# Graph attention layers: the low part of the features, the spread product and the gather's index copy change places in their engines' orders

### Which function is being tuned?

```python
def gat_conv(x, src, dst, W, a_src, a_dst, bias):
    n = x.shape[0]
    h = (x @ W).reshape(n, H, C)                       # H = 4, C = 256
    al_s = jnp.einsum('nhc,hc->nh', h, a_src)
    al_d = jnp.einsum('nhc,hc->nh', h, a_dst)
    e = jax.nn.leaky_relu(al_s[src] + al_d[dst], NEG_SLOPE)
    emax = jax.ops.segment_max(e, dst, num_segments=n)
    w = jnp.exp(e - emax[dst])
    denom = jax.ops.segment_sum(w, dst, num_segments=n)
    alpha = w / denom[dst]
    out = jax.ops.segment_sum(h[src] * alpha[:, :, None], dst, num_segments=n)
    return out.reshape(n, H * C) + bias
...
h = jax.nn.relu(gat_conv(x, src, dst, W1, a_src1, a_dst1, b1))
h = jax.nn.relu(gat_conv(h, src, dst, W2, a_src2, a_dst2, b2))
return h @ Wfc + bfc
```

### What does the change do?

On GpSimd, the copy of the next gather's indices moves ahead of the wait for the aggregation, behind a new wait for the earlier gather that read the same index column. On VectorE, `first_low(i)` moves ahead of `prepare(i + 2)` and of the reads of the base offsets. On TensorE, `spread(i + 2)` moves behind the first three matmuls of the item's product (one 128-row chunk of the features, three combinations of high and low parts).

```diff
@@ gpsimd, loop over items @@
                 second_low(i, p)
+
+                wait_apart(e, gathered[1 - p], it * 16 + (16, 32)[p], S["pool_apart"])
+                index(i + 3, 1 - p)
                 wait_apart(e, S["c_done"], i + 2, S["pool_apart"])
-                index(i + 3, 1 - p)
                 gather(i + 3, 1 - p)
                 others(i + 3)
@@ vector, loop over items @@
+                first_low(i, p)
                 prepare(i + 2, it + 1, p)
                 base = [base[1] if p else base_of(e, i + 1), base_of(e, i + 2)]
-                first_low(i, p)
                 softmax_exponents(i + 2, it + 1, p, base[1])
@@ tensor, loop over items @@
                 turn_alpha(i + 1)
-                spread(i + 2)
                 e.wait_ge(S["first_ready"], i + 2)
                 e.wait_ge(S["h0_taken"], i + 1)
...
                 early = (0, 1, 2) if first else (0, 1)
-                product(out, p, early, c0, c1)
+                product(out, p, early[:1], c0, c1)
+                spread(i + 2)
+                product(out, p, early[1:], c0, c1)
                 aggregate(i + 1, 1 - p)
```

### What did one profiled run look like?

How to read it: one execution, slowest core, us unless ns; L and a number is a source line. 1 busy time by engine, 2 the same in 40 slices (tenths; PEclk the granted TensorE clock), 3 DMA queues, 4 the chain that set the end, 5 groups by cost and what they waited for, 6 DMA issues and landing times. The chain is left out here.

```text
span 4144.9 us, 76792 instructions
## 1 busy us (share of the span) xinstructions
PE 3755.7 (91%) x20508; PEld 3151.0 (76%) x20508; DVE 2543.4 (61%) x7400; ACT 2116.1 (51%) x5215; POOL 1192.6 (29%) x1524
## 2 busy tenths in 40 slices
PE   2799999999659999999999688888995999999997
PEld 1599999999659999999999566666664677777775
DVE  9654444454565555555555477777774676777675
ACT  0466666666434444444444466666663444444442
POOL 0333330000132222222222233333332444444442
PEclk9999999999879999999999799999998999999998
DMA  1133333323212222222222222222223333333321
GB/s 63 57 114 112 109 113 115 114 112 115 100 57 85 86 88 80 88 86 86 88 82 86 88 97 96 94 97 96 92 97 110 122 111 111 116 116 111 111 101 39
DMA packets 224349, 398.12 MB, mean 96 GB/s; under 512 B 32794, under 2 KB 114842, under 8 KB 224314
## 3 DMA queue, kind: packets, MB, share of 16 engines
q1 hardware_dynamic: 177306, 271.66, 19.2%
q10 hardware_dynamic: 25184, 84.56, 5.2%
q0 software_dynamic: 21824, 41.50, 3.4%
HBM read 253.23 MB, written 167.66 MB: 102 GB/s over the span
## 5 line engine op out<-in xcount | busy, mean ns | idle before, releaser
L1255 PE MATMUL ps_h<-w_next,features_t_parts 128*128 128x346 f32 (+2 forms) x7680 | 1518.9, 347 | 74.1 <-DVE features_t_parts L1136 74.1
L1255 PEld LDWEIGHTS ps_h<-w_next,features_t_parts 128*128 128x128 f32 x7680 | 1246.7, 189 | 200.3 <-issue 91.4
L1064 ACT ACTIVATE features_t<-ps_t,bias_c 128x128 f32<-128x128 f32 x1296 | 370.7, 369 | 338.6 <-PE ps_t L1249 331.8
L1008 POOL TENSOR_TENSOR features_t_parts<-features_t,features_t_parts 128x512 fp32r<-128x512 f32 x160 | 206.0, 1288 | 1015.4 <-ACT features_t_parts L1071 1015.4
L707 PE MATMUL ps_h<-w,x_norm_t 128*128 128x346 f32 x2844 | 466.6, 321 | 1.6 <-DVE x_norm_t L628 1.6
L707 PEld LDWEIGHTS ps_h<-w,x_norm_t 128*128 128x128 f32 x2844 | 458.2, 189 | 8.4 <-issue 1.9
L1050 ACT ACTIVATE weights_steep<-ps_b,exponent_shifts 128x64 f32<-128x64 f32 x656 | 215.2, 328 | 407.9 <-DVE exponents L1156 407.9
L1181 DVE SCALAR_TENSOR_TENSOR state<-state,base_scale,ps_a 128x256 f32<-128x256 f32 x648 | 267.8, 476 | 44.2 <-PE ps_a L1241 43.7
L1143 DVE TENSOR_REDUCE edge_max<-ps_b 128x4 f32<-128x256 f32 x164 | 69.2, 422 | 326.4 <-PE ps_b L1225 326.4
L1899 PE MATMUL ps_rot<-g_xn_t,wq 128*128 128x512 f32 x960 | 248.6, 410 | 12.3 <-DMA g_xn_t<-x_norm_t_parts 12.3
L628 DVE TENSOR_TENSOR x_norm_t<-ps_h,x_norm_t 128x512 fp32r<-128x512 f32 x79 | 54.7, 692 | 308.0 <-ACT x_norm_t L559 308.0
(11 more groups left out here) (354 smaller groups left out, 6338.7 us busy)
## 6 DMA issues: line engine op xcount, KB each, us to landing
state<-h_table SPq DMA_DIRECT2D x166, 520.0 KB, 3.6
h_table<-next_rows SPq DMA_DIRECT2D x80, 520.0 KB, 2.7
h_table<-h_rows ACTq DMA_DIRECT2D x79, 520.0 KB, 2.7
g_xn_t<-x_norm_t_parts SPq DMA_DIRECT2D x80, 512.0 KB, 5.9
x_norm_t_parts<-x_norm_t ACTq DMA_DIRECT2D x79, 512.0 KB, 3.5
gnn_out<-next_rows SPq DMA_DIRECT2D x80, 256.0 KB, 2.0
x_rows<-in_x_dram SPq DMA_DIRECT2D x78, 256.0 KB, 2.6
g_x_sum<-in_x_dram SPq DMA_DIRECT2D x39, 512.0 KB, 3.8
```

What stands on the lines that cost most here:

```text
L1008: e.tensor_tensor(ft[:, p, 1, D:HC], ff[:, 1, :], ft[:, p, 0, D:HC].bitcast(f32), ALU.subtract).then_inc(S["second_ready"], 1)
L1064: last = e.activation(ff[:, j, b * P:(b + 1) * P], pst[:, b * P:(b + 1) * P], ACT.Relu, bias=bcol[:, 4 * j + b:4 * j + b + 1])
L1255: last = e.matmul(out, ft[:, p, a, k * P:(k + 1) * P], w[:, b, k, c0:c1], start=(k == 0 and n == 0), stop=(k == KH - 1 and n == 2))
```

### How long did it take before?

| what | value |
|---|---|
| time, median of 3 runs | 4150.14 us (4142.32 to 4151.56) |
| the profiled execution, and its span | 4146.5 us, 4144.9 us |
| TensorE busy over the span | 3755.7 us (91%) |
| VectorE busy | 2543.4 us (61%) |
| ScalarE busy | 2116.1 us (51%) |
| GpSimd busy | 1192.6 us (29%) |
| first and last spread product (both layers) | 1175.5 us, 3122.6 us |
| spread products, both layers | 164 |

### What happened to the run time?

Change in run time: -1.2%.

| kernel | median (runs) | ratio, 95% interval |
|---|---|---|
| before | 4148.46 us (4142.32 to 4151.56, 4) | |
| changed | 4099.02 us (4097.78 to 4102.41, 4) | 0.9884 [0.9867, 0.9901] |

The change makes the kernel 49.4 us faster (4148.46 - 4099.02). The profiled executions differ by 44.1 us (4144.9 - 4100.8). From the first to the last row maximum of the second layer (`edge_max`, 82 items, so 81 steps) it was 3122.9 - 2340.1 = 783 us and is 3078.5 - 2338.6 = 740 us: 43 of the 44 us come from there, a step of 9.7 us becoming one of 9.1.

What follows compares the result with a forecast made beforehand. It took TensorE's second-layer wait for the low part, closed by a ring through GpSimd's gather and VectorE, as the limit: 4150 - 82 x 0.35 = 4150 - 29 = 4121 us, 8 times in 10 between 4085 and 4148.

Steps and rivals of the forecast that it cites:

- Where it acts: Two attention layers: 0 in the first, where TensorE is busy 1100.00 of 1100.00 us; the gain comes in the second.
- The ceiling: Second layer, TensorE's wait for the low part: 0.93 us each, 82 items, so at most about 76 us can come back.
- The index copy: GpSimd, second layer: taking the copy and its delay out of the gather's path saves about 1 us there.
- the ring: Second layer: aggregation ends, index copied, gather, VectorE waits 0.56 us for rows, prepares, makes low part; TensorE idles 0.51 us.
- The low part: VectorE, second layer: it can end near 2618.8 in place of 2619.82, a microsecond earlier, and TensorE's products then start at once.
- the 29 us: Forecast gain in the second layer: 82 items x 0.35 us kept, taken off 4150 us.
- What is given back: Second layer: row maximum up to 0.7 us later, combination behind it; half or more returned, 0.3 to 0.4 of 0.93 kept.
- The other side: VectorE's path longer by 0.7 us less 0.56 us gather wait: 82 x 0.14 = 11 us slower, 4161 us; chance slower 0.08.

### Why was the prediction right in direction and short in size?

The main cause of the 49.4 us: in the second attention layer TensorE no longer waits for the first low part. Before, VectorE made it behind the gathered rows, the preparation and the reads of the base offsets, and TensorE stood idle for 67.0 us in 72 items for it; after, this wait is in no item. The low part moved ahead of all three, with nothing else changed, gave 41.8 us, as TensorE then waited 0.68 us an item for the preparation; the spread moved behind the first three products as well took off 9.5 us more (4108.80 to 4099.27 us), and the index copy nothing more. Moved ahead of the reads alone, with nothing else changed, the low part gave 65.4 us. There the wait for the low part fell from 0.93 to 0.07 us an item. So of what stood ahead of it, the reads were the part that had to go, and the rest of the change, beyond that one place, cost more than it gained.

- Where it acts. The forecast was nothing in the first layer, where TensorE is busy all the time, and all of the effect in the second. That held: 43 of the 44 us between the two profiled spans lie in the second layer.
- The ceiling. The forecast was at most 76 us from the wait of 0.93 us an item. The best order measured came to 65.4 us with all work done. Only with GpSimd's low part cut to 8 columns as well was a kernel faster still, by 95.4 us. The waits of TensorE alone do not give that: it was idle for 500 - 449.58 = 50.42 us in 500, 0.98 us an item, or 80 us in 82. The other part in that kernel's trace is TensorE's busy time, 8.69 us an item before and 8.56 us there. Part of this fall is the granted clock, which in the execution profiled before dropped to 0.50 three times in the layer, at some 1.5 us of TensorE's time each; where the rest comes from is not shown.
- The index copy. The prediction put about 1 us an item on it. This step was mis-sized: alone the copy gave 24.5 us, 0.3 us an item, since only the copy itself left the ring and the 0.9 us ahead of the gather stayed. In the whole change it gave nothing (4099.27 us without it, 4099.02 us with it), for VectorE's wait for the rows is hidden behind the wait for the high part, and GpSimd copies the index when its second low part is done, at 2604.92 us, just as the aggregation ends.
- The low part. The prediction had it end about 1 us earlier, and explained the delay by gather and preparation. It passed over the reads, 1.11 us in every second item and 0.32 us in the others, though the 0.32 stood in a row that it used; the item it read was the milder of the two kinds. In items with two reads TensorE had waited 1.38 us and not 0.51, as in this one of the kernel before:

```profile
2609.99 0.69 DVE L1136 TENSOR_TENSOR features_t_parts<-features_t,features_t_parts 128x512 fp32r<-128x512 f32 x1 [1.11 <-issue]
...
2610.81 1.66 PE L1255 MATMUL ps_h<-w_next,features_t_parts 128*128 128x512 f32 x6 [1.38 <-DVE features_t_parts L1136]
```

  In such an item the low part had more to gain than the 1 us of the prediction: its high part was there at 2607.82, 2.2 us before it began. The ceiling held all the same, as it came from the average of both kinds. How much of what was missing in the 29 us is due to this was not measured.
- What is given back. The prediction kept 0.35 of 0.93 us; 0.60 were kept (49.4 / 82), or 0.53 by the layer's trace (43 / 81). The 0.35 was an estimate with no row behind it, and this is the term that made the sum too small. The mechanism it named, a row maximum up to 0.7 us later with the combination behind it, is only half right. The row maximum does wait now, and the combination is what TensorE now waits for (0.47 us an item). But what ended that wait last was no longer the spread: it was a four-column copy on VectorE that runs at the same time as GpSimd's second low part and lasts until that is done, 1.23 and 0.73 us in turn (0.98 us on average) in place of 0.17. With that low part shortened the changed kernel took 4055.03 us, 44 us less, and the kernel before, with the same cut, stayed at 4150.21 us (4150.43 us without it). The hold was there before too, as in these two rows of the kernel before:

```profile
2601.48 1.28 POOL L1008 TENSOR_TENSOR features_t_parts<-features_t,features_t_parts 128x512 fp32r<-128x512 f32 x1 [3.73 <-ACT features_t_parts L1071]
2601.55 1.23 DVE L1152 TENSOR_SCALAR exponent_shifts<-state 128x4 f32<-128x4 f32 x1
```

  It cost nothing, because the combination then waited for the aggregation anyway (41.4 us in 71 items of the second layer). In the changed kernel this wait is gone, and the hold is on the path.
- The other side. The prediction's 11 us slower needed the row maximum's delay to reach the end of the ring in full. VectorE was idle ahead of the row maximum for 0.85 us an item (46.6 us in 55), but only the 0.60 us in the items with one read were a wait for the spread; in the others the row maximum began 0.54 us after the spread's end, and the 1.1 us were the reads. With the hold cut out, this idle time stayed at 0.85 us an item (50.2 us in 59) and the kernel was 44 us faster, so it was not what closed the ring.

On the hold itself, the Trainium skill, in SBUF — State Buffer, section "Who interferes with whom", says that VectorE and GpSimd share a port pair under an exclusive lock, taken by VectorE's copies in their two-port mode and, against a GpSimd instruction that reads SBUF, by VectorE instructions with two SBUF inputs, and that on this chip `tensor_reduce` never contends. The changed kernel's trace agrees on the copy: GpSimd's low part ran from 2612.87 to 2614.14 us, and the copy begun at 2613.42 ended with it. The row maximum inside the same stretch took 0.42 us as always, but it reads TensorE's result bank, so this does not test the statement for a reduction of data in SBUF.

What stays open: why the order with the low part just ahead of the reads is 14 us faster than the whole change. Its combination starts 0.2 and 0.6 us after the aggregation's end in two items that I read (2615.22 to 2615.44, 2606.40 to 2607.00), against 1.0 us in the changed kernel. That fits a row maximum that comes earlier beside GpSimd's low part, so that more of the exponents are done when the hold begins. No run took these two apart.

### What carries over to other kernels?

VectorE's register reads have no row of their own in this profile: they are idle time put down to "issue", or even to another engine that had ended well before. Where such a gap stands ahead of what another engine waits for, try first to move it. Two ways to shorten the same wait do not add: the index copy was worth 24.5 us alone and nothing beside the low part's move, so time each part alone and all of them together. And when a wait goes, look at once for what runs at the same time further along the chain: a small instruction at many times its usual length was held here by another engine; such a hold costs nothing while its successor waits anyway, and becomes the limit when that wait is gone.

### What did the runs show of the hardware that was not expected?

- A VectorE instruction of four columns that takes 0.15 to 0.17 us alone took up to 1.25 us beside GpSimd's 1.27 us subtraction of 512 columns. The hold moves with the timing: it fell on the copy of the state in the changed kernel (983 ns on average), and in the kernel with the low part ahead of the reads on a sum or a subtraction of the exponents, as in these two items of its timeline:

```profile
2604.88 1.27 POOL L1008 TENSOR_TENSOR features_t_parts<-features_t,features_t_parts 128x512 fp32r<-128x512 f32 x1 [3.73 <-ACT features_t_parts L1071]
2604.91 1.25 DVE L1148 TENSOR_TENSOR state<-edge_max,state 128x4 f32<-128x4 f32 x1
...
2613.96 1.27 POOL L1008 TENSOR_TENSOR features_t_parts<-features_t,features_t_parts 128x512 fp32r<-128x512 f32 x1 [3.95 <-ACT features_t_parts L1071]
2614.05 1.20 DVE L1154 TENSOR_TENSOR exponent_shifts<-state,new_old_max 128x4 f32<-128x4 f32 x1
```

- An indirect gather started 1.12 us after the aggregation that it waited for, though its index had been ready since long before; with the index copied behind the wait it was 1.40 us. Most of the delay is not the index copy's; what it consists of was not measured.
- Two reads of a base offset into registers left VectorE idle for 1.11 us behind an instruction of 0.42 us, one for 0.32 us. Behind the low part of 0.69 us, in the kernel with the low part just ahead of the reads, two left 0.6 us and one left none: part of the time of the reads is hidden beside the instruction ahead of them.
